# The last layer's experts in two parts of two batches, each part with a list of its own

## The edit

Layer 1's tokens are sorted in two parts of two batches (16 tiles, 23 slots each, 46 slots in all) by a class `Choices`. The first part's list is made in steps 3 to 7 of mixing round 3, and its first four row fetches are issued in that block. The mixer ends after three steps of round 4. What then was left of the mixer (batch 3's layer norm, residual, second norm, turns and logits), the second part's list, and the sums of the first 16 tiles are put between slots 0 to 16 and behind slot 34, in one block `finish` with the slots themselves. The expert weights are loaded in mixing round 3 into a region (`arena`) that the mixer's early buffers have left. Semaphores of the first mixer are cleared and used again.

```diff
@@ -37,6 +37,12 @@
 SLOTS = tuple(c * TILES + NE for c in CHOICES)
 WIDTH = (3 * F0, 2 * F1 + F1 // P + P)
 LATE = (80, 112)
+PARTS = 2
+PART_TILES = TILES // PARTS
+PART_SLOTS = PART_TILES + NE - 1
+OWN_SLOTS = PARTS * PART_SLOTS
+MARK = 8
+FETCHED_EARLY = 4
...
@@ -140,7 +150,10 @@
 
     with ExitStack() as ctx:
         sb = lambda name, shape, dt=F32: ctx.enter_context(nc.sbuf_tensor("ma_" + name, shape, dt))
-        sem = lambda name: m.kept.enter_context(nc.semaphore("ma_" + name))
+        def sem(name):
+            m.over.append(m.first_sems.enter_context(nc.semaphore("ma_" + name)))
+            return m.over[-1]
...
         @block.sync
         def _(sp):
+            for over in m.over:
+                sp.sem_clear(over)
...
-def combine(nc, m):
-
-    GROUP = 4
-    GROUPS = TILES // GROUP
-    BUFFERS = 4
+def finish(nc, m):
...
+    EARLY_TILES = PART_TILES
+    group_of = lambda s: s // PART_SLOTS * PART_GROUPS + s % PART_SLOTS // GROUP
+    last_slot = lambda g: g // PART_GROUPS * PART_SLOTS + min((g % PART_GROUPS + 1) * GROUP, PART_SLOTS) - 1
+    TURN_BACK = (0, 1)
+    STATS, ROOT, SHIFT, APPLY, WEIGH, ADD, MORE_STATS, ROOT2, SCALE = 0, 1, 2, (2, 3), (3, 4), (4, 5), 6, 6, 7
+    TURN, LOGITS, BACK = (8, 9), 10, (10, 11)
+    CHOOSE, COUNT, NUMBER, MARKS, GATHER, TAKE = 11, 11, 12, 14, 15, 16
+    FIRST_SUM = PART_SLOTS + 11
+    SUMS = tuple(FIRST_SUM + 2 + GROUP * g for g in range(EARLY_TILES // GROUP))
+    stored_before = SLOTS[0] // (2 * GROUP)
+    pieces = [("back", LAST - 1, r) for r in range(2)] + [("turn", LAST, r) for r in range(2)]
+    pieces += [("back", LAST, r) for r in range(2)]
+    place = {key: i for i, key in enumerate(pieces)}
...
+            def fetch(s):
+                if s == PART_SLOTS:
+                    pool.wait_ge(late.take_done, 1)
+                    pool.wait_ge(m.rows_stored, 16 * NBATCH * 2)
+                pool.wait_ge(turned, base + s - AHEAD + 1)
+                pool.indirect_dma_start(rows[s % ROWS][:], None, m.xs[1][s // PART_SLOTS], bass.IndirectOffsetOnAxis(
+                    ap=m.take[:, s:s + 1], axis=0)).then_inc(fetched[s % ROWS], 16)
+
+            def fetch_sum(t):
+                g = t // GROUP
+                if t == 0:
+                    for r in range(2):
+                        pool.wait_ge(stored[r], 16 * (stored_before + PART_GROUPS // 2))
+                if t == EARLY_TILES:
+                    for r in range(2):
+                        pool.wait_ge(stored[r], 16 * (stored_before + GROUPS // 2))
+                if t % GROUP == 0 and g >= BUFFERS:
+                    pool.wait_ge(summed, 2 * (g - BUFFERS + 1))
+                pool.indirect_dma_start(y[g % BUFFERS][:, t % GROUP, :], None, m.ys[1][t // PART_TILES], bass.IndirectOffsetOnAxis(
+                    ap=m.where[:, 0, t:t + 1], axis=0)).then_inc(y_fetched[g % BUFFERS], 16)
+
+            for s in range(FETCHED_EARLY, slots):
+                fetch(s)
+                if s >= FIRST_SUM and s - FIRST_SUM < EARLY_TILES:
+                    fetch_sum(s - FIRST_SUM)
+            for t in range(slots - FIRST_SUM, TILES):
+                fetch_sum(t)
...
+            def side(key):
+                kind, n, r = key
+                if place[key] > 0:
+                    pe.wait_ge(side_read, place[key])
+                if kind == "turn":
+                    pe.wait_ge(xn_done, (r + 1) * HALF)
+                for t in range(r * HALF, (r + 1) * HALF):
+                    source = (m.rows[:, n * BT + t, :] if kind == "turn" else
+                              m.hT[:, n, PAD + t * P:PAD + (t + 1) * P])
+                    tr = pe.transpose(side_ps[:, t % HALF * P:(t % HALF + 1) * P], source, m.ident[:])
+                tr.then_inc(side_done, 1)
+
+            def logits():
+                pe.wait_ge(side_read, place["turn", LAST, 1] + 1)
+                for t in range(BT):
+                    mm = pe.matmul(lg_ps[:, t * NE:(t + 1) * NE], m.hT[:, LAST, PAD + t * P:PAD + (t + 1) * P], m.gate1[:],
+                                   start=True, stop=True)
+                mm.then_inc(lg_done, 1)
...
+            for i in range(slots + 3):
+                if i < slots:
+                    turn(i)
+                if 1 <= i < slots + 1:
+                    widen(i - 1)
+                if i >= 3:
+                    narrow(i - 3)
+                if i in TURN_BACK:
+                    side(("back", LAST - 1, i - TURN_BACK[0]))
+                if i in TURN:
+                    side(("turn", LAST, i - TURN[0]))
+                if i == LOGITS:
+                    logits()
+                if i in BACK:
+                    side(("back", LAST, i - BACK[0]))
+                if i == COUNT:
+                    pe.wait_ge(late.chosen_done, 1)
+                    late.count(pe).then_inc(late.counted, 1)
+                if i == GATHER:
+                    pe.wait_ge(late.marked, PART_TILES // MARK)
+                    late.gather(pe).then_inc(late.taken, 1)
...
+            def root(ready, log_done, done):
+                act.wait_ge(ready, 1)
+                act.activation(rstd[:], rstd[:], ACT.Ln).then_inc(log_done, 1)
+                act.wait_ge(log_done, 1)
+                act.activation(rstd[:], rstd[:], ACT.Exp, scale=-0.5).then_inc(done, 1)
...
+                if i < slots:
+                    read_turned(i)
+                if i >= 1:
+                    activate(i - 1)
+                if i in TURN_BACK:
+                    read_side(("back", LAST - 1, i - TURN_BACK[0]))
+                if i == ROOT:
+                    root(ln_var, ln_log, ln_rstd)
+                if i in APPLY:
+                    apply(i - APPLY[0])
+                if i == ROOT2:
+                    root(var2, log2, rstd2)
+                if i in TURN:
+                    read_side(("turn", LAST, i - TURN[0]))
+                if i in BACK:
+                    read_side(("back", LAST, i - BACK[0]))
...
+            def copy_weights(s):
+                within = s % PART_SLOTS
+                if within % READ == 0:
+                    count = min(READ, PART_SLOTS - within)
+                    dve.load(registers[0:count], m.owner[0:1, s:s + count])
+                if s >= WS:
+                    dve.wait_ge(out_read, base + s - WS + 1)
+                expert = dve.snap(registers[within % READ], min_val=0, max_val=NE - 1)
+                dve.tensor_copy(w[s % WS][:], m.w[1][:, bass.ds(expert, 1), :].rearrange("p o f -> p (o f)")
+                                ).then_inc(copied, 1)
+
...
+            def tile_stats(source):
+                for t in range(BT):
+                    step(dve.bn_stats(stats[:, t, :], source[:, t, :]))
+                settle()
+
+            def moments(ready):
+                even, odd = stats[:, :, 1], stats[:, :, 4]
+                step(dve.tensor_tensor(d1[:], even, odd, ALU.subtract))
+                step(dve.tensor_tensor(mean[:], even, odd, ALU.add))
+                step(dve.scalar_tensor_tensor(d2[:], stats[:, :, 2], P * EPS, stats[:, :, 5], ALU.add, ALU.add))
+                settle()
+                step(dve.tensor_scalar(mean[:], mean[:], 0.5, None, ALU.mult))
+                step(dve.scalar_tensor_tensor(d1[:], d1[:], 0.25, d1[:], ALU.mult, ALU.mult))
+                settle()
+                dve.scalar_tensor_tensor(rstd[:], d2[:], 1.0 / P, d1[:], ALU.mult, ALU.add).then_inc(ready, 1)
+
+            def shift_norm():
+                dve.wait_ge(ln_rstd, 1)
+                dve.scalar_tensor_tensor(shifted[:], mean[:], -1.0, rstd[:], ALU.mult, ALU.mult).then_inc(shift_done, 1)
+
+            def weigh(h):
+                dve.wait_ge(applied, h + 1)
+                part = o[:, h * HALF:(h + 1) * HALF, :]
+                gate = m.lng_gate[:, LAST, :].unsqueeze(1).broadcast_to([P, HALF, P])
+                dve.tensor_tensor(part, part, gate, ALU.mult).then_inc(weighed, 1)
+
+            def add(h):
+                dve.wait_ge(weighed, h + 1)
+                x = m.X[:, LAST * BT + h * HALF:LAST * BT + (h + 1) * HALF, :]
+                dve.tensor_tensor(x, x, o[:, h * HALF:(h + 1) * HALF, :], ALU.add).then_inc(x_done, 1)
+
+            def normalize():
+                dve.wait_ge(rstd2, 1)
+                for t in range(BT):
+                    dve.tensor_scalar(m.rows[:, LAST * BT + t, :], m.X[:, LAST * BT + t, :], mean[:, t:t + 1], rstd[:, t:t + 1],
+                                      ALU.subtract, ALU.mult).then_inc(xn_done, 1)
+
+            def read_logits():
+                dve.wait_ge(lg_done, 1)
+                dve.tensor_copy(m.logits[1][:, LAST * BT * NE:], lg_ps).then_inc(lg_read, 1)
+                dve.wait_ge(lg_read, 1)
+
+            def sum_group(g):
+                dve.wait_ge(y_fetched[g % BUFFERS], y_before + 16 * GROUP * (g // BUFFERS + 1))
                 ys = y[g % BUFFERS]
                 tiles = slice(g * GROUP, (g + 1) * GROUP)
```

(203 more changed lines are left out.)

197 lines of the change are left out of this document (173 added, 24 removed).

## The computation

```python
h = _layernorm(x) * (1 + ca) + sa
x = x + ga * mixer(h)                  # ends in: layernorm(h + y @ W_out) * ln_g + ln_b
h = _layernorm(x) * (1 + cb) + sb

gate_logits = einsum('bsd,ed->bse', h, gate_w) + gate_b + expert_bias
top_idx = argmax(gate_logits, -1)      # one of 8 experts for each of 4096 tokens
for e in range(8):
    mask = (top_idx == e)[..., None]
    t = relu(einsum('bsd,df->bsf', h, w1[e]) + b1[e])        # 128 -> 512
    out = out + mask * (einsum('bsf,fd->bsd', t, w2[e]) + b2[e])   # 512 -> 128
x = x + gb * out
```

## Where the time went without the edit

| | before |
| --- | --- |
| time, median of 3 runs | 1152.28 us (1151.45 to 1155.91) |
| profiled execution, its span | 1175.1 us |
| PE busy, share of the span | 878.0 us (75%) |
| DVE (vector engine) busy | 887.3 us (76%) |
| ACT (scalar engine) busy | 630.2 us (54%) |
| POOL busy | 738.3 us (63%) |

### Its profile

The page is one execution under the profiler, slowest core; times in us unless marked ns, Lnnn a source line. Parts: engine busy times, 40 slices in busy tenths (PEclk is TensorE's granted clock), DMA queues, the critical chain, the costliest instruction groups (busy, mean ns, idle before and its releaser), DMA issues. The chain is left out here.

```text
span 1175.1 us, 14982 instructions
## 1 busy us (share of the span) xinstructions
PE 878.0 (75%) x4244; PEld 565.5 (48%) x4244; DVE 887.3 (76%) x1790; ACT 630.2 (54%) x1401; POOL 738.3 (63%) x508
## 2 busy tenths in 40 slices
PE   7797769886987787753999736596987978349930
PEld 4243324334433433333999713264665767339920
DVE  4896999899979999966666555486896878465512
ACT  4787635874587465516343313656567684246710
POOL 0898799989988999702666376355433443037646
PEclk8999989998999898865999967598989977569975
DMA  6644445455544554340233312111101020142323
GB/s 185 184 131 131 125 147 166 137 157 160 162 131 143 164 164 156 113 164 13 71 85 87 72 50 68 45 34 50 45 2 64 28 74 19 54 165 73 71 63 98
DMA packets 90905, 118.95 MB, mean 101 GB/s; under 512 B 12508, under 2 KB 48804, under 8 KB 90696
## 3 DMA queue, kind: packets, MB, share of 16 engines
q1 hardware_dynamic: 84168, 104.34, 28.7%
q0 software_dynamic: 6656, 13.64, 5.0%
HBM read 103.70 MB, written 14.25 MB: 100 GB/s over the span
## 5 line engine op out<-in xcount | busy, mean ns | idle before, releaser
L687 POOL TENSOR_TENSOR ma_bu<-ma_u,ma_row_b 128x1024 f32<-128x1024 f32 x128 | 300.7, 2377 | 15.6 <-DVE ma_u L898 8.0
L416 PE MATMUL y_ps<-ma_h,ident 128*128 128x512 f32 x512 | 254.1, 635 | 27.4 <-POOL ma_h L697 23.1
L1215 POOL DMA_INDIRECT s_rows<-xs,take x112 | 128.9, 1151 | 162.3 <-POOLq L951 105.6
L563 ACT ACTIVATE decay_ps<-ma_delta,negA 128x512 f32<-128x512 f32 x256 | 172.5, 686 | 85.8 <-DVE ma_h L790 82.9
L416 PEld LDWEIGHTS y_ps<-ma_h,ident 128*128 128x128 f32 x512 | 100.4, 204 | 156.1 <-issue 111.1
L1568 POOL TENSOR_TENSOR mi_dec<-mi_dec,mi_gm 128x512 f32<-128x512 f32 x32 | 40.7, 1272 | 135.0 <-DVE mi_gm L2033 111.5
L1232 PE MATMUL s_up_ps<-s_xt,s_w 128*128 128x128 f32 x896 | 122.6, 282 | 1.2 <-ACT s_xt L1259 1.2
L780 DVE TENSOR_TENSOR_SCAN decay_ps<-decay_ps,ma_carry,ma_bu 128x512 f32<-128x512 f32 x88 | 110.1, 1271 | 12.6 <-issue 9.7
L790 DVE TENSOR_TENSOR ma_h<-decay_ps,ma_row_c 128x512 f32<-128x512 f32 x176 | 116.9, 665 | 0.0
L1232 PEld LDWEIGHTS s_up_ps<-s_xt,s_w 128*128 128x128 f32 x896 | 113.2, 198 | 1.6 <-DVE s_w L1291 1.0
L697 POOL TENSOR_TENSOR ma_h<-ma_h,ma_row_c 128x1024 f32<-128x1024 f32 x40 | 97.1, 2428 | 17.4 <-DVE ma_h L780 15.6
(11 more groups left out here) (323 smaller groups left out, 1766.0 us busy)
## 6 DMA issues: line engine op xcount, KB each, us to landing
ma_row_b<-bc_rows SPq DMA_DIRECT2D x128, 256.0 KB, 3.6
ma_row_c<-bc_rows SPq DMA_DIRECT2D x128, 256.0 KB, 3.3
mi_cs<-cs_rows SPq DMA_DIRECT2D x32, 256.0 KB
ys<-s_outs SPq DMA_DIRECT2D x28, 256.0 KB
w<-in_experts SPq DMA_DIRECT2D x1, 4112.0 KB, 14.9
w<-in_experts SPq DMA_DIRECT2D x1, 3072.0 KB, 10.3
xs<-rows SPq DMA_DIRECT2D x4, 512.0 KB, 3.4
out<-X SPq DMA_DIRECT2D x8, 256.0 KB
```

The source lines that it names most:

```text
L416: mm = pe.matmul(y_ps[:, j, :], m.ident[:], h[g % HS][:, j, :], start=False, stop=True, skip_group_check=True)
L563: act.activation(decay[s % DS][:], delta[b % 2][:, j, col(c)], ACT.Exp, scale=m.negA0[:, j, n:n + 1]).then_inc(decay_done, 1)
L687: pool.tensor_tensor(bu[g % BUS][:], u[b % 2][:, :, col(c)], both(row_b[g % BS]), ALU.mult).then_inc(bu_done, 1)
L1215: pool.indirect_dma_start(rows[s % ROWS][:], None, m.xs[layer], bass.IndirectOffsetOnAxis(ap=m.take[:, s:s + 1], axis=0)).then_inc(fetched ...
```

## Timing with the edit

Faster: a run takes 1.2% less time than it did.

| | time, median | ratio to before, 95% interval |
| --- | --- | --- |
| before | 1152.82 us (4 runs) | |
| after, first measurement | 1140.59 us (4 runs) | 0.9881 [0.9846, 0.9917] |
| after, second | 1136.49 us (6 runs, before 1153.16) | 0.9850 [0.9814, 0.9885] |
| after, third | 1135.12 us (6 runs, before 1154.71) | 0.9839 [0.9810, 0.9867] |

The change is worth 12 to 20 us, 1.2 to 1.6% by the ratios. The profiled execution of after has a span of 1132.3 us, that of before 1175.1. These 43 us are no measure of the change: that first profile of before is slower than every timed run of before, and the stages ahead of the change (layer 0's slots, the early mixing rounds) took 25 us longer in it than in that of after. A second profile of before has a span of 1155.8 us. So stages are compared from a point behind that code, the statistics of the first layer norm in mixing round 3.

A forecast was written before the change was run, and what follows sets the result against it. Vector engine taken as the bound up to the mixing rounds (25.27 of 27 us busy), PE 98% busy in the slots; -28 -3 +32 -21 = -20, 2 given back: 1134 us, range 1117 to 1152.

The forecast's parts named there:

- the serial stretch between the mixer and the experts: Last mixing output to first weight copy: of 41.9 us, 3 stay and 11 come back, so -28 us.
- The first list: Mixing round 3, vector engine: about 11 us of small steps for 16 tiles fall straight on the path.
- six more slots: Slots' stretch: 46 slots instead of 40, at 1.9 us a slot, add 11 us.
- the norms and the second list: First seventeen slots: 8 us of extra PE work, some 25 us on the vector engine; with stalls, +16 us.
- the sums beside the last twelve: Slots sharing the pool's queue with sum fetches: 1.28 us an issue, 2.6 us a slot; after the lead of four, +5.
- row fetches made early: Start of the slots: the first row fetches are already made, about -3 us.
- coupled waits: No place named: 2 us given back from the saving of 20 for coupled in-order waits.
- 20 us saved behind the last slot: After the last slot: half of 32 fetches issued beside slots, 16 x 1.28 = -20 us; boundary about -1 more.
- The way to slower: First seventeen slots: stalls leave PE at 0.5 clock, +32 us, about 1166 us; chance of slower 0.09.
- the forecast's 18: Whole change: -20 us summed from the terms, less 2 given back.

## Review

### Why the prediction was right, and what in it was off

The forecast was 1134 us with a range of 1117 to 1152; the three measurements gave 1140.6, 1136.5 and 1135.1 us, with before at 1153 to 1155. The change makes the kernel 12 to 20 us faster, and from the last common point on the traces show 207.0 and 205.6 us of before against 189.0, 188.9 and 189.2 of after.

**The main cause is the serial stretch between the mixer and the experts.** It took 41.8 us: the last batch's norms and logits, the load of the expert weights, one list for 32 tiles, and two changes of blocks with 3.0 and 1.3 us of idle vector engine. It takes 4.1 us now, one change of blocks. With the 19.3 us saved behind the last slot that makes 57.0 us gone from the path; 10.3 us in the mixing round and 28.7 in the slots come back, and 18.0 are left. The 10.3 were forecast for the right reason, the 28.7 came out right by luck, as two errors cancelled.

**The first list costs its full length in the mixing round.** Forecast 11 us, measured 10.3 between the traces, and 10.4 in the trace of a kernel without that list (7.3 us in its time). The vector engine was busy for 25.3 of 27 us there in the kernel before, so what is put in comes out at the end. The place is still worth having: with the same list made behind the mixer the kernel was 11.9 us slower (7.7 us in the stretch of the trace), since there counting, the first row fetches and the change of blocks stand in line with it.

**The slots got 28.7 us longer, as forecast (29), but not for the reasons given.** The forecast was 11 us for six more slots, 16 for the norms and the second list beside the first seventeen slots (8 of it extra matmul work, the rest vector work beyond that engine's slack, and stalls), 5 for the sums beside the last twelve, and 3 less for row fetches made early.

The sums cost 10, not 5. With their fetches behind the last row fetch and the vector engine's sums behind the slots, the slots' stretch was 101.9 us instead of 112.0. The prediction priced only the queue, two fetches of 1.28 us in a slot of 1.9 less a lead of four. That part measured 6.2 us of matmul engine waiting for rows, at 1.37 us a fetch. The step that was missing is the vector engine's share, booked at nothing (2 us were given back for coupled waits, without a place): it waits for the sums' rows with slot results behind it. With its sums three slots later and the same queue the stretch was 3.1 us shorter.

The norms, the second list and the early fetches together cost 7, not 13: what the 101.9 have over the 83.1 of before is 18.8, and six slots at 1.9 take 11.4 of it. The trace of after has 7.5 us of extra matmul work up to 1036, as forecast, and 5.5 us of idle matmul engine from the first weight copy to 1036, where 8 were booked for vector work and stalls; without the second list's 11 us of instructions the stretch was 5.8 us shorter. In the kernel before, the matmul engine idled for 4.6 us in its slots, 3.4 of it as it waited for the first rows; the early fetches take that away, near the 3 booked. These parts make 19.8 us where 18.8 were measured, and which of them is too large was not settled. So one error is 5 us too little and the other some 6 too much.

**The sums were rightly taken as 20 us saved behind the last slot (19.3 measured), but the way it was done gives half of it back.** One in-order queue issues both the rows that the slots wait for and the sums' rows, at 1.25 us a fetch and up to 2.2 where it is slow, and it has no room for two a slot. With the same fetches merely placed behind the last row fetch (and the vector engine's sums behind the slots), where the first of them still run while the last slots are computed, the kernel took 1132.4 us against 1136.5; with a lead of eight fetches besides, 1124.6 against 1135.1. The vector engine's own waits for those rows are a smaller part: with its sums three slots later the slots' stretch was 3.1 us shorter, and the time did not move. A lead of eight alone, with the order kept, took the matmul engine's waits for rows from 6.2 to 1.5 us and the kernel to 1126.8 us.

**The way to slower did not come.** The matmul clock was to stay at half speed in the first slots; the granted clock is 0.72 of full in the first 10 us, near the 0.66 in the first 11.5 us of the slots before, and 1.00 from 1000 on, with 4.5 us of idle time in the 36 us up to 1036.

**The first measurement's 12 us against the forecast's 18** is most likely variation ahead of the change. The other two measurements gave 17 and 20 us. The point where the compared stretch begins lay at 943.3, 943.4 and 950.9 us in three profiles of after and at 950.2 and 968.1 in two of before, while the stretch behind it repeats within 0.4 us in after and 1.4 us in before. Why the early rounds vary so was not tested.

### What to carry to other kernels

When a serial stage is folded into a pipelined one, price it by engine: here 11 us of list on an engine with slack cost about half of their length, and a list of the same size on an engine that was 94% busy cost all of it. Price every engine that an added stage uses: the forecast took the sums' queue and left out the vector engine that waits for it. Before fetches for the next stage are put between those of the running one, count what one in-order queue can issue for each step (here 1.37 us a fetch against 1.9 us a slot); give the running stage's fetches all the lead that its buffers allow and put the others behind them. Two profiles of one kernel may differ by more than the change does, so compare from a point that both share.

### What the runs showed of the hardware

The indirect fetches issued by POOL in the mixer's block seem to hold up the change of blocks. In five runs the first matmul of the next block comes 5.9 us behind the end of the last such issue: 983.68 to 989.58 in after, 991.27 to 997.18 in its third run, 982.64 to 988.54 without the first list, 985.47 to 991.37 with the longer lead, and 999.64 to 1005.54 with the list behind the mixer. The matmul engine had idled for 2.5 us before it in the run without the first list, for 11.95 in that with the list behind the mixer, and for 1.3 in the others, so the distance to the fetches is what stays the same. The timeline of POOL and of PE in after:

```profile
982.73 0.95 POOL L2083 DMA_INDIRECT own_rows<-xs,take  x1 [0.30 <-issue]
```

```profile
989.58 0.45 PE L1438 MATMUL fi_xt_ps<-ident,own_rows 128*128 128x128 f32 x1 [1.35 <-PEq L1901]
```

That the block's end waits for these fetches' data is a guess; no kernel here issues the same fetches behind the change of blocks. The Trainium skill says on the page "Perfetto Trace Analysis", section "DMA Instruction — SWDGE (GPSIMD)", that the profiler ends such an instruction when its descriptors are written and not when the data has arrived. The trace agrees: the issue of the last row fetch takes 0.95 us in after, and in the chain of waits its rows are used 3.61 us behind its start:

```profile
1090.55 3.61 DMA own_rows<-xs,take
1094.16 0.04 issue
1094.21 0.33 PE fi_xt_ps L1438
```

One issue of such a fetch takes 0.94 us as a rule, but 1.4 to 1.95 us now and then (1.95 at 1073.65 in after, as the vector engine copies weights and reads out slots). Whether the vector engine's copies cause this was not tried.
